# The last pair's tail moved to VectorE in a windowed top-k attention kernel

**Profile.** The page is one execution under the profiler, slowest core; times in us unless marked ns, Lnnn a source line. Parts: engine busy times, 40 slices in busy tenths (PEclk is TensorE's granted clock), DMA queues, the critical chain, the costliest instruction groups (busy, mean ns, idle before and its releaser), DMA issues.

```text
span 387.5 us, 19214 instructions
## 1 busy us (share of the span) xinstructions
PE 295.0 (76%) x6108; PEld 209.3 (54%) x6108; DVE 357.2 (92%) x3175; ACT 282.4 (73%) x990; POOL 282.1 (73%) x456
## 2 busy tenths in 40 slices
PE   7558878868787878787879787876868888878554
PEld 4234546646564656565656565554645565656442
DVE  3876999999999999999999999999999999999930
ACT  3572868889797877786867868787868686878753
POOL 3655699877878786969687877787786868785631
PEclk9897999989999999999998989999999898989865
DMA  8500110201111111111010201111111110110000
GB/s 257 135 1 27 62 39 8 73 26 60 44 62 42 58 41 58 41 46 52 33 54 18 66 35 58 41 58 41 58 41 58 41 41 24 41 51 9 9 9 14
DMA packets 20389, 18.66 MB, mean 48 GB/s; under 512 B 1920, under 2 KB 19968, under 8 KB 20352
## 3 DMA queue, kind: packets, MB, share of 16 engines
q1 hardware_dynamic: 19776, 16.65, 12.9%
q10 hardware_dynamic: 576, 1.52, 1.1%
HBM read 3.62 MB, written 2.10 MB: 15 GB/s over the span
## 4 chain that ended last, share of the span: by engine, by line
DVE 78%; PE 7%; ACT 5%; issue 3%; POOL 3%; DMA 2%; SPq 0%; POOLq 0%; DVEq 0%; another core or an unknown queue 0%; ACTq 0%
DVE R L969 46%; DVE top L964 23%; DVE first L964 8%; DMA X<-x 2%; DVE XN L875 1%; POOL W L481 1%; PE bank L1029 1%; PE bank L1116 1%; PE bank L1103 1%; PE bank L1078 1%; PE bank L1085 1%; ACT WT L722 1%; PE bank L1124 1%; PE bank L1023 1%; ACT Q L602 0%
## 5 line engine op out<-in xcount | busy, mean ns | idle before, releaser
L969 DVE MATCH_REPLACE8 R<-top,R 128x67 f32<-128x67 f32 x768 | 154.7, 214 | 0.0
L964 DVE MAX8 top<-R 128x8 f32<-128x67 f32 x768 | 117.3, 216 | 0.0
L481 POOL TENSOR_TENSOR W<-Y,R 128x268 f32<-128x268 f32 x64 | 48.1, 752 | 51.9 <-DVE R L969 25.1
L461 POOL TENSOR_TENSOR A<-Q,HM 128x512 f32 (+1 forms) x64 | 67.7, 1067 | 6.2 <-PE bank L1085 4.3
L1103 PE MATMUL bank<-CO,W 128*128 128x128 f32 x256 | 41.3, 285 | 32.4 <-POOL W L481 32.4
L969 DVE MATCH_VALUE_LOAD R<-top,R 128x8 f32 x768 | 61.4, 80 | 0.0
L969 DVE MATCH_REPLACE8 R<-first,S 128x67 f32<-128x67 f32 x256 | 51.6, 214 | 0.0
L1103 PEld LDWEIGHTS bank<-CO,W 128*128 128x128 f32 x256 | 28.9, 143 | 39.2 <-issue 25.9
L964 DVE MAX8 first<-S 128x8 f32<-128x67 f32 x256 | 39.2, 216 | 4.2 <-ACT S L610 4.2
L1078 PE MATMUL bank<-KN,MH 128*32 128x268 f32 x480 | 42.0, 423 | 0.0
L1085 PE MATMUL bank<-KQ,A 128*32 128x67 f32 x1920 | 41.3, 227 | 0.2 <-issue 0.2
(11 more groups left out here) (146 smaller groups left out, 695.9 us busy)
## 6 DMA issues: line engine op xcount, KB each, us to landing
KQ<-Q SPq DMA_DIRECT2D x30, 160.0 KB, 2.1
KN<-Q SPq DMA_DIRECT2D x30, 160.0 KB, 2.1
HV<-HT SPq DMA_DIRECT2D x16, 160.0 KB, 2.1
X<-x SPq DMA_DIRECT2D x8, 256.0 KB, 8.1
out<-OUT SPq DMA_DIRECT2D x32, 64.0 KB, 1.5
CO<-consts ACTq DMA_DIRECT2D x1, 541.5 KB, 7.3
WE<-weights ACTq DMA_DIRECT2D x1, 449.0 KB, 5.0
WE<-weights ACTq DMA_DIRECT2D x1, 433.5 KB, 8.2
```

Source lines behind the costliest of these rows:

```text
L461: g.tensor_tensor(A[:, u].rearrange("p s k (h t) -> p (s k) h t", t=ROWS), q, m.to_broadcast([P, RUNS, NH, ROWS]), ALU.mult).then_inc(expa ...
L481: g.tensor_tensor(frame, Y[:, u], R[:, u], ALU.mult).then_inc(weights_ready, 1)
L964: v.max(found[:, k], src[:, u, k]).then_inc(top8_found[slot], 1)
L969: v.match_replace(R[:, u, k], found[:, k], src[:, u, k], TAKEN).then_inc(group_taken if r == ROUNDS - 1 else marked[slot], 1)
```

**Old kernel.**

| what | before |
|---|---|
| time, median of 3 runs | 390.57 us |
| the profiled execution: its time, its span | 389.43 us, 387.5 us |
| VectorE busy | 357.2 us (92%) |
| TensorE, ScalarE, GpSimd busy | 295.0, 282.4, 282.1 us |
| mean granted TensorE clock | 0.932 |
| start of the last weighing (GpSimd) | 371.48 us |
| start of the last result copy (ScalarE) | 385.27 us |

**Reference program.**

```python
h = layernorm(x) * (1 + ca) + sa
q, v = relu(h @ enc_q), relu(h @ enc_v)                  # per head
dist = sqrt(((k_windows - q) ** 2 * metric).sum(-1))     # the 64 tokens up to the own one
topd, loc = smallest 32 of dist
infl = exp(-topd); infl = infl / (infl.sum() + 1e-8)
context = einsum(infl, v[loc]) + gate * 0.1 * (q / |q|) @ (hebb_U @ hebb_V)
x = x + ga * ((q * context) @ decoder)
h = layernorm(x) * (1 + cb) + sb
out = x + gb * (real(ifft(fft(h) @ w)) + bias)           # one matrix FF and a bias FB
```

**Change tried.** For the last pair, and of the weighing for its last unit alone, work goes to VectorE, written out behind its last marks; the lists of GpSimd and ScalarE end one pair earlier. The denominator's logarithm, exponential and Newton step are replaced by one reciprocal, the sums of the normalisation by the statistics instructions. Half of the last unit's transposed weights goes through another bank and is copied by VectorE, the other half by ScalarE. The last pair has its own tiles and banks.

```diff
+            def last_weigh():
...
+                dve.wait_ge(exp_ready, 2 * PAIRS)
+                dve.wait_ge(group_taken, GB * 2 * PAIRS)
+                dve.wait_ge(wt_ready, 2 * PAIRS - 2)
+                v.tensor_tensor(frame, Y[:, u], R[:, u], ALU.mult).then_inc(last_weights, 1)
+            def last_transposed():
+                dve.wait_ge(last_upper, 1)
+                ks = slice(GB // 2, GB)
+                v.tensor_scalar(WT[:, ks, 1].rearrange("p k g h t -> p k (g h t)"), pW[0][:, ks], 1.0 / TAKEN, None,
+                                ALU.mult).then_inc(last_wt_half, 1)
+            def last_context():
+                dve.wait_ge(context_ready, PAIRS)
+                v.tensor_scalar(DENL[:], pD, 1e-8, None, ALU.add).then_inc(last_chain, 1)
+                dve.wait_ge(last_chain, 1)
+                v.reciprocal(RRL[:], DENL[:]).then_inc(last_chain, 1)
+                dve.wait_ge(last_chain, 2)
+                v.tensor_tensor(CRL[:], pC, RRL[:], ALU.mult).then_inc(last_chain, 1)
...
+                v.tensor_tensor(CGL[:].rearrange("p (r t) -> p r t", r=RUNS), CRL[:].rearrange("p (r t) -> p r t", r=RUNS),
+                                by_run[:, :, LAST % 2, :], ALU.add).then_inc(last_chain, 1)
+                dve.wait_ge(last_chain, 4)
+                v.tensor_tensor(OL[:].rearrange("p (r t) -> p r t", r=RUNS), CGL[:].rearrange("p (r t) -> p r t", r=RUNS),
+                                runs(Q, column(LAST, LAST % 2), [1, RUN]), ALU.mult).then_inc(last_o_ready, 1)
+            def last_norm():
+                dve.wait_ge(last_x1, 1)
+                then(v.bn_stats(stats2[:], X1L[:]))
+                v.bn_aggr(mv2[:], stats2[:]).then_inc(last_mv, 1)
...
+                v.tensor_scalar(XN2L[:], X1L[:], mv2[:, 0:1], rstd2L[:], ALU.subtract, ALU.mult).then_inc(last_xn2, 1)
+            def last_result():
+                dve.wait_ge(xt2_ready, PAIRS)
+                v.tensor_scalar(H2L[:], pTL, mod[:, 4, b:b + 1], mod[:, 3, b:b + 1], ALU.mult,
+                                ALU.add).then_inc(last_h2, 1)
+                dve.wait_ge(y_ready, PAIRS)
+                v.tensor_copy(OUTL[:], pYL).then_inc(last_out, 1)
...
+            def last_residual():
+                act.wait_ge(att_ready, PAIRS)
+                a.activation(X1L[:], pAL, ACT.Copy).then_inc(last_x1, 1)
+                act.wait_ge(last_mv, 1)
+                then(a.activation(lnv2L[:], mv2[:, 1:2], ACT.Ln, bias=1e-5))
+                a.activation(rstd2L[:], lnv2L[:], ACT.Exp, scale=-0.5).then_inc(last_rstd, 1)
...
+                    if last_group:
+                        pe.wait_ge(last_weights, 1)
+                        pe.wait_ge(wt_copied, n)
+                        for k in range(GB // 2, GB):
+                            last = t.transpose(pW[0][:, k], W[:, e, u, k], ident)
+                        last.then_inc(last_upper, 1)
...
+                    for k in range(GB // 2 if last_group else GB):
                         last = t.transpose(pW[u][:, k], W[:, e, u, k], ident)
                     last.then_inc(wt_ready, 1)
...
+                if isinstance(k, int) and k == LAST:
+                    t.matmul(pAL, ident, X[:, k], start=True, stop=False)
+                    pe.wait_ge(last_o_ready, 1)
+                    t.matmul(pAL, OL[:], DEC[:, k // PB], start=False, stop=True).then_inc(att_ready, 1)
...
+                elif isinstance(k, int) and k == LAST - 1:
+                    need(pe, xn2_ready, k + 1)
+                    t.transpose(pT30, XN2[:], ident).then_inc(xt2_ready, 1)
                 elif known(k, PAIRS):
                     need(pe, xn2_ready, k + 1)
                     need(pe, den_ready, min(k + 2, PAIRS) if isinstance(k, int) else k + 2)
```

More of the change, by code:

```diff
@@ L164, in build @@
         OUT = sb("OUT", [P, D])
+        DENL = sb("DENL", [P, P])
+        RRL = sb("RRL", [P, P])
+        CRL = sb("CRL", [P, P])
+        CGL = sb("CGL", [P, P])
+        OL = sb("OL", [P, P])
+        X1L = sb("X1L", [P, D])
+        stats2 = sb("stats2", [P, 6])
+        mv2 = sb("mv2", [P, 2])
+        lnv2L = sb("lnv2L", [P, 1])
+        rstd2L = sb("rstd2L", [P, 1])
+        XN2L = sb("XN2L", [P, D])
+        H2L = sb("H2L", [P, P])
+        OUTL = sb("OUTL", [P, D])
         bank = [ctx.enter_context(nc.psum_tensor(f"bank{k}", [P, 512], F32)) for k in range(8)]
@@ L176, in build @@
         pY = bank[7][:, 2 * P:3 * P]
+        pT30 = bank[0][:, 0:P]
+        pTL = bank[1][:, 0:P]
+        pAL = bank[4][:, 0:P]
+        pYL = bank[6][:, 0:P]
+        LAST = PAIRS - 1
         x_loaded = [sem(f"x_loaded{w}") for w in range(B * UNITS)]
@@ L274, in build @@
         stored = sem("stored")
+        last_weights = sem("last_weights")
+        last_wt_half = sem("last_wt_half")
+        last_upper = sem("last_upper")
+        last_chain = sem("last_chain")
+        last_o_ready = sem("last_o_ready")
+        last_x1 = sem("last_x1")
+        last_mv = sem("last_mv")
+        last_rstd = sem("last_rstd")
+        last_xn2 = sem("last_xn2")
+        last_h2 = sem("last_h2")
+        last_out = sem("last_out")
         LAG = 2
@@ L342, in store @@
             def store(k):
-                if known(k, PAIRS):
+                if isinstance(k, int) and k == LAST:
+                    sp.wait_ge(last_out, 1)
+                    sp.dma_start(out[k * P:(k + 1) * P, :], OUTL[:, :]).then_inc(stored, 16)
+                elif known(k, PAIRS):
                     need(sp, out_ready, k + 1)
@@ L472, in weigh @@
             def weigh(n, e, u):
-                if known(n, 2 * PAIRS):
+                if known(n, 2 * PAIRS - 1):
                     need(pool, exp_ready, n + 1)
@@ L483, in refined @@
             def refined(k):
-                if known(k, PAIRS):
+                if known(k, LAST):
                     need(pool, den_ready, k + 1)
@@ L721, in weights_t @@
                     need(act, context_ready, i)
-                    a.activation(WT[:, :, u].rearrange("p k g h t -> p k (g h t)"), pW[u], ACT.Copy,
+                    ks = slice(0, GB // 2 if isinstance(n, int) and n == 2 * PAIRS - 1 else GB)
+                    a.activation(WT[:, ks, u].rearrange("p k g h t -> p k (g h t)"), pW[u][:, ks], ACT.Copy,
                                  scale=1.0 / TAKEN).then_inc(wt_copied, 1)
             def denominator(k):
-                if known(k, PAIRS):
+                if known(k, LAST):
                     need(act, context_ready, k + 1)
@@ L785, in modulate @@
             def modulate(k):
-                if known(k, PAIRS):
+                if known(k, LAST):
                     need(act, xt2_ready, k + 1)
                     b = k // PB
-                    a.activation(H2[:], pT, ACT.Identity, bias=mod[:, 3, bass.ds(b, 1)],
+                    source = pT30 if isinstance(k, int) and k == LAST - 1 else pT
+                    a.activation(H2[:], source, ACT.Identity, bias=mod[:, 3, bass.ds(b, 1)],
                                  scale=mod[:, 4, bass.ds(b, 1)]).then_inc(h2_ready, 1)
             def result(k):
-                if known(k, PAIRS):
+                if known(k, LAST):
                     need(act, y_ready, k + 1)
@@ L797, in result @@
                     a.activation(OUT[:], pY, ACT.Copy).then_inc(out_ready, 1)
+            def last_residual():
[4 more added lines that the diff above has]
+                a.activation(rstd2L[:], lnv2L[:], ACT.Exp, scale=-0.5).then_inc(last_rstd, 1)
             def residual(k):
-                if known(k, PAIRS):
+                if isinstance(k, int) and k == LAST:
+                    last_residual()
+                elif known(k, PAIRS):
                     need(act, att_ready, k + 1)
@@ L986, in _ @@
             run(dve, body)
+            def last_weigh():
+                u = 1
+                w = W[:, LAST % 2, u]
+                frame = bass.AP(tensor=w.tensor, offset=w.offset + (LAST % 2) * RUN + u * ROWS,
+                                ap=[list(w.ap[0]), [P + STEP, GB], [1, SPAN]])
+                dve.wait_ge(exp_ready, 2 * PAIRS)
+                dve.wait_ge(group_taken, GB * 2 * PAIRS)
+                dve.wait_ge(wt_ready, 2 * PAIRS - 2)
+                v.tensor_tensor(frame, Y[:, u], R[:, u], ALU.mult).then_inc(last_weights, 1)
@@ new lines, in last_transposed @@
+            def last_transposed():
[10 more added lines that the diff above has]
+                v.tensor_tensor(CRL[:], pC, RRL[:], ALU.mult).then_inc(last_chain, 1)
+                dve.wait_ge(last_chain, 3)
+                dve.wait_ge(heb_ready, PAIRS // 2)
+                by_run = G[:].rearrange("p (r e t) -> p r e t", e=2, t=RUN)
+                v.tensor_tensor(CGL[:].rearrange("p (r t) -> p r t", r=RUNS), CRL[:].rearrange("p (r t) -> p r t", r=RUNS),
[3 more added lines that the diff above has]
+                                runs(Q, column(LAST, LAST % 2), [1, RUN]), ALU.mult).then_inc(last_o_ready, 1)
@@ new lines, in last_norm @@
+            def last_norm():
```

(44 more changed lines are left out.)

**After the run.** The edit saved 0.89% of the run time.

The changed kernel took 385.70 us (median of 8 runs, 385.34 to 387.83) against 390.52 us (8 runs, 388.58 to 390.70). Run against run the ratio is 0.9911, 95% interval 0.9893 to 0.9930: 0.9% faster, 390.52 x 0.9911 = 387.0 us. Executions of both kernels scatter over some 2 us, and most of the kernel before fell near its highest time, most of the changed kernel near its lowest: the medians lie 4.82 us apart, the lowest times 3.24 us and the highest 2.87 us. The profiled execution of the changed kernel took 387.15 us with a span of 385.3 us.

What follows compares the result with a forecast made beforehand. VectorE was taken to bound the kernel until 371 us, then a serial tail: 0.3, 0.2, 2.25 and 0.7 us off, about 3.5 us together, taking 390.57 to 387.0 us, between 385.9 and 388.1.

Steps and rivals of the forecast that it cites:

- Weighing on VectorE: Tail behind the last mark: weighing, 0.76 us on GpSimd, takes about 0.45 us on VectorE; 0.3 us off.
- estimate of 0.45 us for 268 elements: Price of the last weighing on VectorE, estimated from 0.28 us for statistics over 128 elements.
- The prediction's source: Profile row giving 0.28 us for statistics over 128 elements, from which the weighing's 0.45 us was estimated.
- Halved copy: Weights' copy before TensorE's loads: halving gives at most the 0.23 us those loads still waited; 0.2 us off.
- Denominator to product: Denominator, scaling, gate and product, 4.0 us: five VectorE operations at about 0.3 us plus 0.05 us hand-overs make 1.75; 2.25 off.
- The prediction's rival: Reciprocal iterates per element, over 4 us for 128, kernel ends at 390.9 us; no chance of its own given.
- Normalisation: Attention matmul's end to normalisation's end, 2.48 us: becomes about 1.75 us with copy, statistics and short steps; 0.7 us off.
- prediction's bound of 0.49 us: Last step of the last pair's normalisation on VectorE: up to 0.49 us.
- Modulation and result: End of the tail, on VectorE: taken as even, since a form with two scalar columns is not cheap there.
- The feed-forward of pair 30: Pair before the last, ahead of the last attention on TensorE: should be done just as the product comes.

**Why the prediction was right, and which terms were mis-sized.**

**The main cause.** The kernel got faster because behind the last mark there is one chain in which every operation waits for the one before, and its longest stretch, from the denominator to the gated product, fell from 4.00 to 2.31 us: four ScalarE steps and six GpSimd operations became five on VectorE. With that stretch alone put back on ScalarE and GpSimd the tail behind the last mark grew from 13.16 to 15.15 us, and the time stood at 0.9961 of the kernel before instead of 0.9911. That is 1.99 of 3.00 us (spans are read to 0.1 us): about 1.70 us in the stretch itself, and 0.31 us in the attention matmul behind it, for which the cause stays open.

**The prediction of 387.0 us held, with errors that partly offset one another.** It took what each part of the tail would lose and added that up to 3.5 us; the tail lost 3.00 us. The ratio 0.9911 on 390.52 us makes 387.0 us, but that this meets the forecast to the tenth is luck: the tail's 3.00 us alone would make 387.5 us, and the difference lies within the scatter of the executions. The median over all runs, 385.70 us, lies 0.2 us under the stated range of 385.9 to 388.1 us; the two medians are 4.82 us apart, more than the tail lost, because most executions of the kernel before fell near its highest time and most of the changed kernel near its lowest.

- *Weighing on VectorE, 0.3 us forecast:* right, 0.35 us (0.90 to 0.55). With the weighing back on GpSimd the tail grew by 0.33 us. For the estimate of 0.45 us for 268 elements the trace has 437 ns. The prediction's source, 0.28 us for statistics over 128 elements, would in proportion have made 0.59 us; the 0.45 us holds a fixed part for which its row gave no number, so its closeness is partly luck. The Trainium skill, in "VectorE: DVE Perf Modes" under "The TRN2 errata — SBUF-src ops pay a fixed extra latency per instruction", gives (N+151)/0.96 ns for an fp32 addition of two tensors, from which come estimates of 436 ns for 268 and 291 ns for 128 elements. The trace agrees: 437 ns for the weighing, a product over 268, and 292 ns for the addition of the gate term over 128.
- *Halved copy, 0.2 us forecast:* wrong, nothing. The step that failed was to read the idle 0.23 us in front of TensorE's weight loads, which the profile ended with ScalarE's copy of the weights, as time that a shorter copy takes off. In the changed kernel ScalarE's half ended at 374.26 us and the loads began at 374.63 us, with 0.22 us idle and no engine named; ahead of them on TensorE stood the base matmuls of pair 30's result, and that these set the start is read from the order; no run moved them. With the copy put back whole, weighing to first load was 1.94 us as with the half and as before.
- *Denominator to product, five operations at 0.3 us, 2.25 us forecast:* the mechanism was right, one term was mis-sized. Four of the five took 0.30 us, and a hand-over on VectorE 0.02 us instead of 0.05, but the reciprocal took 0.96 us, and so 1.69 us came off. The prediction's rival, a reciprocal that works element by element and takes over 4 us for 128, was right in kind and far off in size; no row gave its 4 us. Taken over 64, 64 and 128 columns in turn it cost 0.55, 0.55 and 0.95 us: 0.40 us for 64 columns, about 6.25 ns each. At two columns, all that the kernel before showed of it (0.166 us), that price is hidden in the fixed part.
- *Reciprocal, the price of a column:* the Trainium skill, in "VectorE: DVE Perf Modes" under "First, the fixed hardware budget", says that the reciprocal is an iterated divide with a repeat count of 8. Read as eight cycles a column at the 0.96 GHz that the same page of the Trainium skill gives for VectorE, that would be an estimate of 8.3 ns a column. The runs show a cost by the column, but of 6.25 ns, and the measurement decides.
- *Normalisation, 0.7 us forecast:* right, 0.71 us; with it back on ScalarE the tail grew by 0.70 us. Its last step, with two scalar columns (mean and inverse deviation), took 0.35 us here, under the prediction's bound of 0.49 us.
- *Modulation and result, taken as even:* right, 2.13 to 2.11 us.
- *The attention matmul was not in the sum and gave 0.31 us.* It ran at a granted clock of 1.00 of full speed after the change and at 0.50 before, that is 2.4 and 1.2 GHz.
- *Denominators and context on TensorE were not in the sum either and cost 0.11 us:* the context's matmuls took 0.90 us at a mean granted clock of 0.50 after the change, 0.80 us at 0.72 before.
- *The feed-forward of pair 30, expected just in time for the product:* it was earlier; attention's own base matmul, which TensorE issues behind it, ended at 378.24 us and the product at 378.89 us.

**What to carry to other kernels.**

At the end of a kernel, where one chain is left, count operations and the price of each on the engine at hand: here fewer, shorter links gave what they saved nearly in full, and the parts added up (3.07 us put back one by one, 3.00 us in all). A short idle time in front of a matmul, with the name of a copy on it, is no promise: look at what TensorE still has to issue ahead of it. An operation seen only on two elements has no price yet; ask for one at full width before it goes into a sum.

**What the runs showed of the hardware that was not expected.**

The granted clock of the attention matmul does not follow from the idle time just before it alone. The matmul in five kernels (start, length, engine, line, operation, idle time before it and releaser): the kernel before,

```profile
380.08 0.79 PE L1144 MATMUL bank<-DEC,O 128*128 128x128 f32 x2 [0.85 <-POOL O L511]
```

the kernel after,

```profile
378.95 0.49 PE L1256 MATMUL bank<-DEC,OL 128*128 128x128 f32 x2 [0.71 <-DVE OL L1064]
```

the one with the last weighing back on GpSimd,

```profile
378.96 0.49 PE L1255 MATMUL bank<-DEC,OL 128*128 128x128 f32 x2 [0.84 <-DVE OL L1064]
```

the one with three reciprocals,

```profile
380.26 0.51 PE L1258 MATMUL bank<-DEC,OL 128*128 128x128 f32 x2 [1.89 <-DVE OL L1066]
```

and the one with the division back on ScalarE and GpSimd:

```profile
380.45 0.80 PE L1255 MATMUL bank<-DEC,O 128*128 128x128 f32 x2 [2.08 <-POOL O L543]
```

The granted clock by stretch (window, length, busy us and count of PE, PEld, DVE, ACT and POOL, then granted clock, DMA share, GB/s), in the kernel before,

```profile
376.00:379.30 3.30, 1.28 (x6) 0.73 (x5) 0.00 (x0) 1.54 (x6) 2.02 (x5) 0.97 0.00 0
380.08:380.89 0.81, 0.79 (x2) 0.50 (x2) 0.00 (x0) 0.00 (x0) 0.00 (x0) 0.50 0.00 0
```

in the kernel after,

```profile
378.95:379.45 0.50, 0.49 (x2) 0.29 (x2) 0.00 (x0) 0.00 (x0) 0.00 (x0) 1.00 0.43 123
```

and in the one with three reciprocals:

```profile
380.26:380.79 0.53, 0.51 (x2) 0.30 (x2) 0.00 (x0) 0.00 (x0) 0.00 (x0) 0.82 0.00 0
```

In the kernel before, TensorE's clock averaged 0.97 from 376.00 to 379.30 us, and behind 0.85 us of idle time it was at 0.50: the matmul took 0.79 us. With the weighing put back it was idle for 0.84 us, as long, and the matmul took 0.49 us, as at the granted clock of 1.00 in the kernel after. Behind 1.89 us, with three reciprocals, it still took 0.51 us at a mean of 0.82; behind 2.08 us, with the division put back, 0.80 us. So the 0.31 us came with the shorter chain, but the shorter wait in front of the matmul does not explain it by itself, and what does stays open.
